# Row inverses of an attention block on VectorE through 32x32 turns in PSUM, and an end stage begun between the last weighted sums

**Trace summary.** How to read it: one execution, slowest core, us unless ns; L and a number is a source line. 1 busy time by engine, 2 the same in 40 slices (tenths; PEclk the granted TensorE clock), 3 DMA queues, 4 the chain that set the end, 5 groups by cost and what they waited for, 6 DMA issues and landing times.

```text
span 2177.4 us, 27450 instructions; the slowest of 8 cores (2164.6 to 2177.4 us)
## 1 busy us (share of the span) xinstructions
PE 1734.3 (80%) x7197; PEld 617.4 (28%) x7340; DVE 1635.7 (75%) x1725; ACT 2010.6 (92%) x1758; POOL 1935.0 (89%) x599
## 2 busy tenths in 40 slices
PE   5867878778777887778777877788777878889879
PEld 2422222222222222222222222222222222222234
DVE  6657677777877687777777787777777677777777
ACT  4679999999999999999999999999999999999931
POOL 4369999999999999999999999999999999999930
PEclk9979999999999999999999999999999899999989
DMA  8410101010010101010010101010010004400022
GB/s 238 122 21 0 25 1 25 1 25 2 1 25 1 25 1 25 1 25 1 1 25 1 25 1 25 1 25 1 1 25 1 15 1 91 147 30 1 1 80 105
DMA packets 16450, 63.58 MB, mean 29 GB/s; under 512 B 3120, under 2 KB 3504, under 8 KB 15152
## 3 DMA queue, kind: packets, MB, share of 16 engines
q1 hardware_dynamic: 13088, 49.75, 7.8%
q0 software_dynamic: 3216, 12.06, 3.2%
HBM read 50.93 MB, written 8.39 MB: 27 GB/s over the span
## 4 chain that ended last, share of the span: by engine, by line
ACT 44%; PE 26%; issue 16%; DVE 13%; DMA 1%; ACTq 1%; DVEq 0%; SPq 0%; another core or an unknown queue 0%
ACT yr L763 25%; ACT yr L774 16%; DVE yr L602 11%; PE pS L359 9%; PE pp L298 5%; PE pA L455 4%; PE pp L308 3%; PE pp L523 2%; ACT sE L789 1%; PE pS L499 1%; DMA xst<-x 1%; PE pA L308 1%; PE pS L319 1%; ACTq L758 0%; ACT sq L769 0%
## 5 line engine op out<-in xcount | busy, mean ns | idle before, releaser
L860 POOL TENSOR_TENSOR wr<-yr 128x2048 bf16<-128x2048 f32 x512 | 1839.2, 3601 | 83.3 <-ACT yr L774 73.5
L602 DVE SCALAR_TENSOR_TENSOR yr<-yr,pS 128x1024 f32<-128x1024 f32 x1024 | 1206.1, 1218 | 471.1 <-ACT yr L763 469.7
L763 ACT ACTIVATE yr<-pS 128x1024 f32<-128x1024 f32 x1024 | 1014.7, 1061 | 33.8 <-PE pS L359 31.4
L774 ACT ACTIVATE yr<-yr 128x2048 f32<-128x2048 f32 x512 | 1001.0, 1955 | 0.0
L359 PE MATMUL pS<-Qh,Kh 68*128 68x512 bf16 x2048 | 621.2, 385 | 386.5 <-DVE yr L602 374.3
L455 PE MATMUL pA<-wr,Vs 128*128 128x512 bf16 x1970 | 680.7, 386 | 3.8 <-POOL wr L860 2.8
L359 PEld LDWEIGHTS pS<-Qh,Kh 68*128 68x128 bf16 x2048 | 141.9, 97 | 783.6 <-issue 769.2
L455 PEld LDWEIGHTS pA<-wr,Vs 128*128 128x128 bf16 x2048 | 188.2, 97 | 332.7 <-issue 140.2
L298 PE MATMUL pp<-XnT,Wkq 128*128 128x512 bf16 x746 | 225.2, 389 | 5.2 <-ACT XnT L747 3.7
L298 PE MATMUL pp<-XnT,Wvg 128*128 128x512 bf16 x746 | 218.7, 380 | 2.8 <-ACT Vs L732 0.9
L298 PEld LDWEIGHTS pp<-XnT,Wkq 128*128 128x128 bf16 x768 | 75.6, 99 | 97.5 <-issue 14.2
(11 more groups left out here) (66 smaller groups left out, 772.6 us busy)
## 6 DMA issues: line engine op xcount, KB each, us to landing
xst<-x SPq DMA_DIRECT2D x32, 512.0 KB, 5.2
xt<-x SPq DMA_DIRECT2D x16, 512.0 KB, 13.5
y<-xt SPq DMA_DIRECT2D x16, 512.0 KB, 2.6
Kh<-st SPq DMA_DIRECT2D x14, 512.0 KB
Wkq<-w_kq POOLq DMA_DIRECT2D x8, 512.0 KB, 5.2
Wvg<-w_vg POOLq DMA_DIRECT2D x8, 512.0 KB, 5.2
wffn<-w_ffn SPq DMA_DIRECT2D x1, 4096.0 KB, 36.0
Qh<-st SPq DMA_DIRECT2D x14, 256.0 KB
```

Of the source, the lines that this page charges most:

```text
L602: vector.scalar_tensor_tensor(out=yr[:, o:o + 1024], in0=yr[:, o:o + 1024], scalar=0.5 / EPS, in1=pS[u % 2][:], op0=ALU.add, op1=ALU.mult) ...
L763: scalar.activation(out=yr[:, o:o + 1024], in_=pS[u % 2][:], func=AF.Abs_reciprocal_sqrt).then_inc(s_p1, 1)
L774: scalar.activation(out=yr[:, o:o + 2048], in_=yr[:, o:o + 2048], func=AF.Abs_reciprocal_sqrt, bias=EPS * EPS, scale=2.0 * EPS).then_inc(s ...
L860: gpsimd.tensor_tensor(out=wr[b % YB][:], in0=yr[:, o:o + 2048], in1=yr[:, o:o + 2048], op=ALU.mult).then_inc(s_sq, 1)
```

**Starting point.**

| what | value |
|---|---|
| time, median of 3 runs | 2181.73 us (2178.85 to 2202.68) |
| profiled execution, its own time | 2179.13 us |
| its span (slowest core, core 2) | 2177.4 us |
| span of the other cores | 2164.6 to 2175.4 us |
| mean granted TensorE clock | 0.972 to 0.981 of full speed |
| busy: ScalarE, GpSimd, TensorE, VectorE | 2010.6, 1935.0, 1734.3, 1635.7 us |

**Computes.**

```python
EPS = 0.0001                      # 16 heads, 64 dims each for Q, K, V, G
def attn(X, W_in, b_in, W_out, b_out):
    P = X @ W_in + b_in           # X: (4, 4096, 1024), after a layernorm
    Q, K, V, G = split(P)         # per head
    W = (EPS + cdist(Q, K)) ** -2
    W = W / (EPS + sum(W, axis=-1, keepdims=True))
    H = G * (W @ V)
    return H @ W_out + b_out      # heads side by side

x = x + attn(layernorm(x), ...)
x = x + layernorm(x) @ sign(weight).T
```

**Patch.** The row inverse moves from ScalarE to VectorE. VectorE turns the 64x512 row sums in place in PSUM in squares of 32x32 (`vector.transpose`), so that the 512 sums, which stood 64 times over, stand in column 0 of each of 16 squares; it adds EPS and takes the reciprocal of those 64x16 values, spreads them by a second turn of a broadcast input into the 64x512 tile sE, and multiplies the accumulator by sE once instead of twice. The steps stand in the loop at offsets 0, 2, 3 and 4 of a period of 8 blocks, where the three steps of before stood at 0, 2 and 4.

The end stage: `out_proj(0)`, `out_proj(1)` and `transpose_x(0)` move on TensorE between the last three groups of weighted sums, and wait for the row blocks that they read, not for all. VectorE's loop ends after block NB + 1, and its work on tiles 0 and 1 stands ahead of the last accumulator's four steps, which come between `stats(1)` and `norm2(1)`. ScalarE's 8 signs are split around the first two tiles' steps, and the first `ffn` waits for each sign by itself. Some tiles move to other addresses (xn2, xn2T in a score buffer that is free by then).

In the diff the bodies of `out_proj`, `transpose_x` and `ffn`, which moved ahead of the loop, are shown once, with their new waits.

```diff
--- before.py
+++ after.py
@@ -118,6 +118,7 @@
     bns = [at(f"bns{i}", [128, 12], F32, o_yr + 36864 + 64 * i) for i in range(2)]
     mv = [at(f"mv{i}", [128, 2], F32, o_lns + 32 * i) for i in range(2)]
     rs = [at(f"rs{i}", [128, 1], F32, o_lns + 64 + 32 * i) for i in range(2)]
+    rinv = at("rinv", [128, 16], F32, o_lns)
 
     woutb = at("woutb", [128, NCH * D], BF16, o_xnt)
     wffn = at("wffn", [128, NCH * D], F32, o_xnt + 16384)
@@ -127,9 +128,12 @@
                + [o_v[0] + 4096 * i for i in range(3)] + [o_k[0], o_k[0] + 4096, o_q[0]]
                + [o_v[1] + 4096 * i for i in range(3)])
     xt = [at(f"xt{i}", [128, D], F32, xt_home[i]) for i in range(NTO)]
-    xn2 = [at(f"xn2{i}", [128, D], BF16, o_yr + 2048 * i) for i in range(2)]
-    xn2T = [at(f"xn2T{i}", [128, D], BF16, o_yr + 4096 + 2048 * i) for i in range(2)]
-    bns2 = [at(f"bns2{i}", [128, 12], F32, o_yr + 8192 + 64 * i) for i in range(2)]
+    o_last = o_yr + 8192 * ((NB - 5) % YB)
+    xn2 = [at(f"xn2{i}", [128, D], BF16, o_last + 2048 * i) for i in range(2)]
+    xn2T = [at(f"xn2T{i}", [128, D], BF16, o_last + 4096 + 2048 * i) for i in range(2)]
+    bns2 = [at(f"bns2{i}", [128, 12], F32, o_sq + 1024 + 64 * i) for i in range(2)]
+    mv2 = [at(f"mv2{i}", [128, 2], F32, o_sq + 1152 + 32 * i) for i in range(2)]
+    rs2 = [at(f"rs2{i}", [128, 1], F32, o_sq + 1216 + 32 * i) for i in range(2)]
 
     es = contextlib.ExitStack()
     pS = [es.enter_context(nc.psum_tensor(f"pS{i}", [128, 1024], F32)) for i in range(2)]
@@ -173,7 +177,6 @@
     s_p3 = sem("p3")
     s_sq = sem("squares")
     s_av = sem("av")
-    s_se = sem("rowinv")
     s_n = sem("normalised")
     s_h = sem("h_done")
     s_wo = sem("wout_loaded")
@@ -461,6 +464,50 @@
             if 1 in halves:
                 i.then_inc(s_av, 1)
 
+        def out_proj(t):
+            if t == 0:
+                tensor.wait_ge(s_wo, 16)
+            if t % 4 == 0:
+                tensor.wait_ge(s_h, NACC - 3 + t // 4)
+            if t < 2:
+                tensor.wait_ge(s_p2, NU - 1 + t)
+            if t >= 2:
+                tensor.wait_ge(s_x1, t - 1)
+            first = NPAIR - 1 if t < NEARLY else 0
+            for half in range(2):
+                for p in range(first, NPAIR):
+                    i = tensor.matmul(pS[t % 2][:, half * 512:(half + 1) * 512],
+                                      Hp[p][:, t * 128:(t + 1) * 128],
+                                      woutb[:, p * D + half * 512:p * D + (half + 1) * 512],
+                                      start=(p == first), stop=(p == NPAIR - 1))
+            i.then_inc(s_o, 1)
+
+        def transpose_x(t):
+            tensor.wait_ge(s_xn2, t + 1)
+            if t < 2:
+                tensor.wait_ge(s_h, NACC - 1 + t)
+            if t >= 2:
+                tensor.wait_ge(s_x2t, t - 1)
+            for c in range(NCH):
+                i = tensor.transpose(pT1[t % 2][:, c * 128:(c + 1) * 128],
+                                     xn2[t % 2][:, c * 128:(c + 1) * 128], ident[:])
+            i.then_inc(s_pt2, 1)
+
+        def ffn(t, half):
+            if half == 0:
+                tensor.wait_ge(s_x2t, t + 1)
+            if t == 0 and half == 0:
+                tensor.wait_ge(s_pe, 2 * NEARLY)
+            if t >= 1:
+                tensor.wait_ge(s_y, 2 * t - 1 + half)
+            for c in range(NCH):
+                if t == 0 and half == 0:
+                    tensor.wait_ge(s_sg, c + 1)
+                i = tensor.matmul(ppb[half], xn2T[t % 2][:, c * 128:(c + 1) * 128],
+                                  sgn[c][:, half * 512:(half + 1) * 512],
+                                  start=(c == 0), stop=(c == NCH - 1))
+            i.then_inc(s_f, 1)
+
         for b in range(NB + LAGB):
             q, j = b // BPP + 1, b % BPP - B0
             extra = b < NB - BPP
@@ -485,49 +532,11 @@
                 early_outproj(j, 1)
             if late >= 0:
                 weighted_v(late + 1, (0, 1), 0 if early or extra and j in BUSY else 4)
-
...
-        out_proj(0)
-        out_proj(1)
-        transpose_x(0)
+            if NB <= b < NB + 2:
+                out_proj(b - NB)
+            if b == NB + 2:
+                transpose_x(0)
+
         out_proj(2)
         for t in range(NTO):
             ffn(t, 0)
@@ -620,21 +629,41 @@
             if j in HILO:
                 hi_lo(q, ppb[0], HILO.index(j))
 
-        def normalise(n, step):
+        def sums_turned(n):
+            a0 = 64 * ((n // 4) % 2)
+            r0 = 64 - a0
+            vector.wait_ge(s_av, 16 * n + 16)
+            if n >= 1:
+                vector.wait_ge(s_n, 5 * n)
+            sums = pA[n % 2][r0:r0 + 64, :]
+            vector.transpose(out=sums, in_=sums).then_inc(s_n, 1)
+            vector.wait_ge(s_n, 5 * n + 1)
+            vector.tensor_scalar(out=rinv[a0:a0 + 64, :],
+                                 in0=sums.rearrange("p (j c) -> p j c", c=32)[:, :, 0],
+                                 scalar1=EPS, scalar2=None, op0=ALU.add).then_inc(s_n, 1)
+            vector.wait_ge(s_n, 5 * n + 2)
+            vector.reciprocal(out=rinv[a0:a0 + 64, :], in_=rinv[a0:a0 + 64, :]).then_inc(s_n, 1)
+
+        def inverse_spread(n):
+            a0 = 64 * ((n // 4) % 2)
+            vector.wait_ge(s_n, 5 * n + 3)
+            vector.transpose(out=sE[a0:a0 + 64, :].rearrange("p (j c) -> p j c", c=32),
+                             in_=rinv[a0:a0 + 64, :].unsqueeze(2).to_broadcast([64, 16, 32])).then_inc(s_n, 1)
+
+        def scale_sums(n):
+            a0 = 64 * ((n // 4) % 2)
+            acc = pA[n % 2][a0:a0 + 64, :]
+            vector.wait_ge(s_n, 5 * n + 4)
+            vector.tensor_tensor(out=acc, in0=acc, in1=sE[a0:a0 + 64, :], op=ALU.mult).then_inc(s_n, 1)
+
+        def gate(n):
             h, qc = n // 4, n % 4
             a0 = 64 * (h % 2)
             acc = pA[n % 2][a0:a0 + 64, :]
-            if step == 0:
-                vector.wait_ge(s_se, n + 1)
-                vector.tensor_tensor(out=acc, in0=acc, in1=sE[a0:a0 + 64, :], op=ALU.mult).then_inc(s_n, 1)
-            elif step == 1:
-                vector.wait_ge(s_n, 2 * n + 1)
-                vector.tensor_tensor(out=acc, in0=acc, in1=sE[a0:a0 + 64, :], op=ALU.mult).then_inc(s_n, 1)
-            else:
-                gated = Hp[h // 2][a0:a0 + 64, qc * 512:(qc + 1) * 512]
-                vector.wait_ge(s_n, 2 * n + 2)
-                vector.wait_ge(s_e0, GPP) if h < 2 else vector.wait_ge(s_ppf, GPP * (h // 2))
-                vector.tensor_tensor(out=gated, in0=acc, in1=gated, op=ALU.mult).then_inc(s_h, 1)
+            gated = Hp[h // 2][a0:a0 + 64, qc * 512:(qc + 1) * 512]
+            vector.wait_ge(s_n, 5 * n + 5)
+            vector.wait_ge(s_e0, GPP) if h < 2 else vector.wait_ge(s_ppf, GPP * (h // 2))
+            vector.tensor_tensor(out=gated, in0=acc, in1=gated, op=ALU.mult).then_inc(s_h, 1)
 
         def add_early(g):
             t, c0 = g // 2, 512 * (g % 2)
@@ -643,7 +672,7 @@
             vector.tensor_tensor(out=xt[t][:, c0:c0 + 512], in0=ppb[g % 2], in1=xt[t][:, c0:c0 + 512],
                                  op=ALU.add).then_inc(s_pe, 1)
 
-        for b in range(NB + DRAIN):
+        for b in range(NB + 2):
             if b < NB:
                 second(2 * b)
                 second(2 * b + 1)
@@ -656,8 +685,16 @@
             elif b < NB and 0 <= b % BPP - B0 - EARLY0 < 4 * NEARLY and (b % BPP - B0 - EARLY0) % 2 == 1:
                 add_early((b % BPP - B0 - EARLY0) // 2)
             k = b - 9 - LAGB
-            if k >= 0 and k % 8 in (0, 2, 4) and k // 8 < NACC:
-                normalise(k // 8, (k % 8) // 2)
+            n = k // 8
+            if k >= 0 and n < NACC:
+                if k % 8 == 0:
+                    sums_turned(n)
+                elif k % 8 == 2:
+                    inverse_spread(n)
+                elif k % 8 == 3:
+                    scale_sums(n)
+                elif k % 8 == 4:
+                    gate(n)
 
         def residual(t):
             vector.wait_ge(s_o, t + 1)
@@ -673,15 +710,17 @@
                 vector.bn_stats(out=bns2[t % 2][:, 6 * half:6 * half + 6],
                                 in_=xt[t][:, 512 * half:512 * (half + 1)]).then_inc(s_bn2, 1)
             vector.wait_ge(s_bn2, 3 * t + 2)
-            vector.bn_aggr(out=mv[t % 2][:], in_=bns2[t % 2][:]).then_inc(s_bn2, 1)
+            vector.bn_aggr(out=mv2[t % 2][:], in_=bns2[t % 2][:]).then_inc(s_bn2, 1)
 
         def norm2(t):
             vector.wait_ge(s_bn2, 3 * t + 3)
             vector.wait_ge(s_rstd2, t + 1)
+            if t == 0:
+                vector.wait_ge(s_av, NU - 8)
             if t >= 2:
                 vector.wait_ge(s_pt2, t - 1)
-            vector.tensor_scalar(out=xn2[t % 2][:], in0=xt[t][:], scalar1=mv[t % 2][:, 0:1],
-                                 scalar2=rs[t % 2][:], op0=ALU.subtract, op1=ALU.mult).then_inc(s_xn2, 1)
```

(48 more changed lines are left out.)

**Forecast.** The prediction took ScalarE to bound the attention loop, nearly tied with GpSimd, which would set the pace afterwards. From 2181.7 us it took 40 us in the loop and 9 us at the end: about 2132 us, range 2112 to 2158.

**Outcome.** The kernel now needs 2.8% less time.

| | before | after |
|---|---|---|
| time, median | 2180.91 us (4 runs, 2178.85 to 2202.68) | 2122.86 us (4 runs, 2122.47 to 2123.94) |
| ratio, 95% interval | | 0.9721 (0.9686 to 0.9756) |
| span of the profiled execution, slowest core | 2177.4 us (core 2) | 2121.2 us (core 3) |
| spans of the other cores | 2164.6 to 2175.4 us | 2116.7 to 2121.0 us |
| mean granted TensorE clock | 0.972 to 0.981 | 0.977 to 0.981 |

A forecast was written before the change was run, and what follows sets the result against it.

The forecast's parts named there:

- an inverse worth 0.86 us: Attention loop: each row inverse holds ScalarE up by about 0.86 us, third passes 4.46 us apart instead of 3.60 us.
- Of 55 us freed on ScalarE, 40 gained: Attention loop: 64 inverses leave ScalarE, some 55 us; GpSimd then sets the pace, so 40 us are gained.
- VectorE pays almost nothing: VectorE's loop steps: first group 1.3 us against about 1.25 us that fit, other groups 0.7 us: nearly free.
- The end stage, 9 us: Last inverse to tile 3's residual sum: tiles 0 and 1 prepared earlier leave VectorE less work, some 9 us less.
- The way to the other side: VectorE's loop: a 2.5 us float32 turn holds each group up, about 2360 us; slower by over 1% given 0.05.

**Why the prediction was right.**

The main cause of the 58 us is that ScalarE, the engine that set the pace of the attention loop, no longer takes the inverse of the row sums 64 times. With a 64x512 inverse put back on ScalarE in the changed kernel, its result unused, the time rose from 2122.9 to 2165.9 us, so 43 of the 58 us came back. With the inverses on VectorE and the old end stage the kernel took 2133.9 us, 45.5 us less than the kernel before beside it (2179.4 us); with the new end stage alone 2173.9 us, 5.5 us less. The prediction was 2132 us, made of 40 us less in the loop and 9 us less at the end; it measured 2122.9 us, 9 us below.

**ScalarE ahead of GpSimd by a little, and an inverse worth 0.86 us.** The prediction read this from the steps between ScalarE's third passes, 4.46 us with an inverse between them and 3.60 us without. It held over the whole loop: in the kernel before, 49 such steps between 400 and 1900 us have a mean of 4.46 us, while all other steps without a further operation have a median of 3.61 us, before and after. The 0.59 us for which the inverse was busy would have been the wrong number (64 x 0.59 = 38 us). The operation behind a third pass otherwise starts 1.80 us behind that pass's start; the inverse in the row block read started 2.02 us behind it (1017.64 us), and the next pass 0.61 us later:

```profile
1019.66 0.59 ACT L789 ACTIVATE sE<-pA 64x512 f32<-64x512 f32 x1
1020.27 1.94 ACT L763 ACTIVATE yr<-pS 128x1024 f32<-128x1024 f32 x2
```

So 0.22 us of the 0.86 us lie ahead of the inverse and 0.61 us in it; the rest is 0.03 us behind it.

**Of 55 us freed on ScalarE, 40 gained.** The estimate was low: the loop got 44 us shorter by the mean of the cores, and 49.6 us on the slowest core. Not all 55 us come, and VectorE is not the reason: the kernel with no inverse on any engine took 2128.4 us, so even ScalarE freed for nothing brought only 51 us. The prediction's reason was that GpSimd would then set the pace. The rows show two engines at one pace instead. In a stretch of 240 us ScalarE is busy for 239.2 us and GpSimd for 238.9 us, where GpSimd had 6.4 us to spare; ScalarE's passes fill a step of 3.61 us, GpSimd's square takes 3.60 us, and of the 37.2 us that GpSimd still waits ahead of its squares 29.0 us end on ScalarE. Which of the two holds the other was not tested: no run made either of them faster still.

**VectorE pays almost nothing.** The prediction set the turn at the 0.70 us of a multiplication of its size and the first group at 1.3 us, against 1.25 us that its step had free. The turn took 0.73 us, the group 1.37 us. Its cost shows in the 5 us between the kernel without any inverse (2128.4 us) and the one with the inverses on VectorE (2133.9 us); by the mean of the cores less than 2 us of them are in the loop.

**The end stage, 9 us.** The prediction added up VectorE's work between the last row sums and the residual sum of tile 3: 9.6 us, where that stretch had taken 19.1 us. From the last row sums to the end the mean of the cores is 8.2 us less, the slowest core 6.2 us less; from the end of GpSimd's last square it is 6.5 and 4.7 us, for the last weighted sums now come later. So this term was too high and the loop's too low, and that the two errors offset each other in part is luck. The order works as predicted, but two instructions that the sum held at 0.8 us took 2.26 and 2.92 us on the slowest core: the normalisations of tiles 0 and 1, which meet work of GpSimd (before, they took 1.07 and 0.81 us). The first ended 0.54 us behind GpSimd's last square (2026.12 and 2026.66 us), and so, within 0.02 us, on all eight cores. The second ended 0.54 us behind GpSimd's first addition of the output bias, which began at 2033.92 us and took 2.34 us. The second was slow on two cores, and those have the longest end (91.2 us; 87.7 to 90.0 us on the others). The first also delays the last weighted sums, for the turn of tile 0 stands ahead of them on TensorE and waited for it for 2.11 us: the sums began 1.2 us behind the last square, where before they began 0.1 us behind it.

One of the two instructions thus waits inside its own duration until the other has ended, and which one it is goes with a difference of some 0.1 us in their starts. On the two slow cores the normalisation of tile 1 was recorded 0.04 and 0.06 us ahead of the addition and still took 2.92 and 2.95 us; on five others it was 0.14 to 0.39 us ahead, took 0.81 us, and the addition took 2.65 to 2.89 us for 2.34 us. The Trainium skill, "SBUF — State Buffer", section "SBUF: two separate sides", says that VectorE's two-port modes and GpSimd share a pair of ports under an exclusive lock, held for the whole instruction; the trace agrees, with both ends 0.54 us behind GpSimd's, but no run here shows in which mode the normalisation runs.

**The way to the other side was underpriced.** The prediction held a turn of 2.5 us for possible and charged VectorE's delay one to one. With two more turns in each row block, 1.59 us more on VectorE, the kernel took 2278.3 us, 155 us more than the changed kernel: 2.5 us per row block (8 blocks of the loop). A VectorE with 19% of idle time did not make the delay up, as the scores of the next block wait for its second pass; TensorE then stood idle for 2.6 us, its granted clock fell to 0.57 in the 4 us behind, and its products took 0.86 to 1.02 us for 0.60. Where the clock stayed at full, a row block took 30.7 us, 1.5 us more than in the changed kernel, so the delay itself was charged nearly rightly; where it fell, in 278 of 364 row blocks, it took 32.5 us. The charge left out what goes with the clock's fall; it had no part in the forecast time.

What stays open: each alone, the two halves gained 5.5 and 45.5 us, 51.0 us together, where the whole change gains 56.5 us against the same runs of the kernel before. Nothing shows that they help each other: the loop of the inverses alone and the end of the end stage alone take what they take in the whole change, within 0.2 us. With the inverses alone the end was 1.9 us longer, which the new end stage spares; with the end stage alone the loop was 2.4 us longer than before, for which no cause was found, and which is less than the kernel before varies from run to run (2174 to 2181 us in most).

**What to carry to other kernels.**

Price an instruction that leaves the slowest engine by the step between that engine's regular passes with and without it, not by its busy time, and read from the runner-up's idle time how much of the gain it will let through. On the engine that takes the work over, look at the idle time of the one step where it lands: 1.4 us into a step with 1.25 us free cost almost nothing, 3.0 us cost 2.5 us each time, though the engine was idle for a fifth of the span. Ask too what the delay does to TensorE's clock behind it. When end work is drawn forward beside a still running GpSimd, look for VectorE instructions that stretch beyond GpSimd's end (here from 0.81 to 2.9 us), and keep what follows them in order (here the turn of tile 0) behind the last work of the loop.

**What the runs showed of the hardware that was not expected.**

VectorE turned 64x512 float32 in place in PSUM in 0.73 us, as fast as it multiplies them (0.70 us). A normalisation of 128x1024 from float32 to bf16, 0.81 us alone, took 2.26 and 2.92 us beside GpSimd on the slowest core; on five cores it was GpSimd's addition that gave way, with 2.65 to 2.89 us for 2.34 us. And 2.6 us without work on TensorE were followed by a granted clock of 0.57 over 4 us: with 1.6 us more on VectorE in each row block, the row blocks in which the clock fell took 32.5 us, the others 30.7 us, and each paid 2.5 us on average.
